# Two heads at a time for batch 0's maxima, and expert blocks of two halves with an expert each

## The diff under test

Three things. First, the maxima of batch 0 are made two heads at a time: four PSUM banks instead of two, and the matmuls of two heads, which lie in different row groups of the array, alternate. What was made for batch 2 ahead of the first slot (turn, projections, and the values of batch 1) is made inside the first slot, the maxima ahead are spread over the first ten pairs of steps as FIRST_MAXIMA says, the modulation rows are made four at once in column groups and stored a slot later, and their weights are loaded earlier. Second, an expert's share of the slots is rounded up to 64 instead of 128, so 39 blocks hold any split, and each block has two halves of 64 slots with an expert each. Gate, up and down matmuls are done per half of the output partitions; the weights of the second half's expert are copied to a fixed buffer by ScalarE (128 x 704 elements) and VectorE (96 x 512). Third, the gate is not gathered with the rows any more (a row is 256 elements instead of 512); it is multiplied onto the sums in the last stage.

```diff
-BLOCKS = (2 * T + EXPERTS * (P - 1)) // P
+GRAIN = 64
+GRAINS = (2 * T + EXPERTS * (GRAIN - 1)) // GRAIN
+SHARES = P // GRAIN
+BLOCKS = (GRAINS + SHARES - 1) // SHARES
...
-MOD_STEPS = (4, 6)
-FIRST = 16
+FIRST_MAXIMA = (1, 4, 2, 4, 2, 4, 2, 2, 2, 4)
...
-    h2_rows = nc.dram_tensor("h2_rows", (T, 2 * HID), F32, kind="Internal").ap()
+    h2_rows = nc.dram_tensor("h2_rows", (T, HID), F32, kind="Internal").ap()
...
+            with nc.sbuf_tensor("second_wgu", [P, 2, KC, 2 * INTER], F32) as second_wgu:
+                with nc.sbuf_tensor("second_wd", [P, 2, 2, HID], F32) as second_wd:
...
+        UNITS = SM + ST
...
+            pair = step // 2
+            first = HEADS + sum(FIRST_MAXIMA[:pair])
+            if pair < len(FIRST_MAXIMA):
+                return tuple(range(first, first + FIRST_MAXIMA[pair]))
+            return tuple(range(min(step + LEAD, BATCH * HEADS), min(step + LEAD + 2, BATCH * HEADS)))
...
+            sp.dma_start(wmod[:, :, 2 * HID:6 * HID], wmod_src[:, :, 2 * HID:6 * HID]).then_inc(wmod_rows_in, 16)
+            load_x(3)
...
-            def first_max_unit(i):
-                e, pair = first_head(i)
-                if i == 0:
-                    pe.wait_ge(head_q_done, 2)
-                after(pe, head_k_done, (1, 2, 3, 4)[i // 4])
-                after(pe, max_done, i - 1)
-                rows = slice(32 * (pair // 2), 32 * (pair // 2) + 32)
+            def first_maxima(i):
+
+                e = first_head(i)[0]
+                pe.wait_ge(head_q_done, 1 if i == 0 else 2)
+                pe.wait_ge(head_k_done, 2 if i == 0 else 4)
+                after(pe, max_done, i - 2)
                 for qt in range(TPB):
-                    mm = pe.matmul(SM[i % 2][:, qt * SEQ:(qt + 1) * SEQ], head_q[rows, e, qt * P:(qt + 1) * P],
-                                   head_k[pair % 2][rows, e, :], start=True, stop=True, tile_position=(32 * (pair // 2), 0))
-                mm.then_inc(psMax, 1)
+                    for n in (i, i + 1):
+                        pair = first_head(n)[1]
+                        rows = slice(32 * (pair // 2), 32 * (pair // 2) + 32)
+                        mm = pe.matmul(UNITS[n % 4][:, qt * SEQ:(qt + 1) * SEQ], head_q[rows, e, qt * P:(qt + 1) * P],
+                                       head_k[pair % 2][rows, e, :], start=True, stop=True, tile_position=(32 * (pair // 2), 0))
+                mm.then_inc(psMax, 2)
...
-            project_heads(head_wq, ST[0], psHeadQ)
             pe.wait_ge(wk_in, 16)
             project_heads(head_wk, ST[1], psHeadK)
-            pe.wait_ge(w_turned, 1)
+            pe.wait_ge(wq_scaled, 1)
+            project_heads(head_wq, ST[0], psHeadQ)
+            pe.wait_ge(w_turned, 2)
             project_q(0)
-            first_max_unit(0)
-            first_max_unit(1)
-            pe.wait_ge(w_turned, 2)
-            project_k(0)
-            for i in range(2, 6):
-                first_max_unit(i)
+            first_maxima(0)
+            project_k(0, tiles=(0,))
+            first_maxima(2)
+            project_k(0, tiles=(1,))
+            first_maxima(4)
             pe.wait_ge(cols_done, 3)
             turn_tokens(1, C)
-            project_q(1)
-            for i in range(6, 10):
-                first_max_unit(i)
+            first_maxima(6)
+            first_maxima(8)
+            project_q(1, tiles=(0,))
+            first_maxima(10)
+            project_q(1, tiles=(1,))
+            first_maxima(12)
+            first_maxima(14)
+            pe.wait_ge(hT_done, 4)
+            turn_maxima(0)
             project_k(1)
-            first_max_unit(10)
-            first_max_unit(11)
             pe.wait_ge(wv_in, 16)
             project_v(0, PV)
-            turn_tokens(2, C)
-            for i in range(12, HEADS):
-                first_max_unit(i)
-            project_q(2)
-            pe.wait_ge(hT_done, 6)
-            turn_maxima(0)
-            project_k(2)
-            pe.wait_ge(v_done, 1)
-            project_v(1, PV)
-            pe.wait_ge(q_lo, 4)
-            pe.wait_ge(k_lo, 4)
+
+            def beside_first_slot(h):
+
+                if h == 0:
+                    pe.wait_ge(m_lo, 1)
+                    turn_tokens(2, C)
+                    pe.wait_ge(v_done, 1)
+                    project_v(1, PV)
+                    project_q(2)
+                    project_k(2)
+                if h == 2:
+                    pe.wait_ge(k_lo, 6)
+                    project_v(2, B)
+                if h == 4:
+                    pe.wait_ge(wmod_rows_in, 16)
+                    modulation_rows()
+                if h == 5:
+                    pe.wait_ge(v_done, 3)
+                    turn_tokens(3, B)
+                if h == 6:
+                    weigh(0, 0)
+                if h == 9:
+                    project_k(3)
+                if h == 10:
+                    weigh(0, 1)
+                if h == 12:
+                    turn_maxima(1)
+                if h == 13:
+                    weigh(0, 2)
+                if h == 15:
+                    project_q(3)
...
-                        ahead_of = maxima_at(b * HEADS + h) + maxima_at(b * HEADS + h + 1)
+                        ahead_of = maxima_at(b * HEADS + h)
+                        beside = ahead_of[0:len(ahead_of) // 2 * 2][0:2]
                         for i in range(2):
                             for kt in range(TPB):
-                                for m in ahead_of[i:i + 1]:
+                                for m in beside[i:i + 1]:
                                     max_half(m // HEADS, m % HEADS, kt)
                                 score_half(b, h + i, kt)
+                    if h % 2 == 1:
+                        if b == 0:
+                            beside_first_slot(h - 1)
+                            beside_first_slot(h)
+                        for m in ahead_of[len(beside):]:
+                            max_unit(m)
+                    if b == 0:
...
+            FIRST_HALF, SECOND_HALF = slice(0, GRAIN), slice(GRAIN, P)
 
             def expand(n, u, e):
                 pe.wait_ge(hbT_done, HEAD + n + 1)
                 pe.wait_ge(hg_done, HEAD + n - 1)
+                pe.wait_ge(second_gu_done, n + 1)
                 for k in range(KC):
-                    mm = pe.matmul(GU[u][:, 0:2 * INTER], hbT[u][:, k, :],
-                                   wgu[:, k, ds(e, 1), :].rearrange("p o n -> p (o n)"), start=(k == 0), stop=(k == KC - 1))
+                    pe.matmul(GU[u][FIRST_HALF, 0:2 * INTER], hbT[u][:, k, FIRST_HALF],
+                              wgu[:, k, ds(e, 1), :].rearrange("p o n -> p (o n)"), start=(k == 0), stop=(k == KC - 1))
+                    mm = pe.matmul(GU[u][SECOND_HALF, 0:2 * INTER], hbT[u][:, k, SECOND_HALF], second_wgu[:, u, k, :],
+                                   start=(k == 0), stop=(k == KC - 1))
...
+                pe.wait_ge(second_wd_done, n + 1)
+                for k in range(2):
+                    pe.matmul(OUT[u][FIRST_HALF, 0:HID], hgT[u][:, k, FIRST_HALF],
+                              wd[:, k, ds(e, 1), :].rearrange("p o n -> p (o n)"), start=(k == 0), stop=(k == 1))
+                    mm = pe.matmul(OUT[u][SECOND_HALF, 0:HID], hgT[u][:, k, SECOND_HALF], second_wd[0:HPAD, u, k, :],
+                                   start=(k == 0), stop=(k == 1))
...
-            def body(n, r, left, batch):
-                u = r % 2
-                if left >= 1:
-                    e = expert(n + 1)
-                if left >= 2:
+            for n in range(BLOCKS):
+                u = n % 2
+                if n + 1 < BLOCKS:
+                    next_at_work = expert(n + 1)
+                if n + 2 < BLOCKS:
                     turn_rows(n + 2)
                 turn_product(n, u)
-                if left >= 1:
-                    expand(n + 1, 1 - u, e)
-                contract(n, u, expert(n))
-
-            blocks(pe, body)
+                if n + 1 < BLOCKS:
+                    expand(n + 1, 1 - u, next_at_work)
+                contract(n, u, at_work)
+                at_work = next_at_work
...
+            def copy_second_gu(n, e):
+                act.wait_ge(psGU, HEAD + n - 1)
+                act.activation(second_wgu[:, n % 2], wgu[:, :, ds(e, 1), :].rearrange("p k o n -> p k (o n)"), ACT.Copy
+                               ).then_inc(second_gu_done, 1)
...
+                    copy_second_gu(n + 2, e)
...
+            def copy_second_wd(n, e):
+                dve.wait_ge(psOut, HEAD + n - 1)
+                dve.tensor_copy(second_wd[0:HPAD, n % 2], wd[:, :, ds(e, 1), :].rearrange("p k o n -> p k (o n)")
+                                ).then_inc(second_wd_done, 1)
...
+                if left >= 1:
+                    e = second_expert(n + 1)
                 dve.wait_ge(psProd, HEAD + n + 1)
                 dve.wait_ge(psOut, HEAD + n - 1)
                 dve.tensor_copy(hgT[u][:], PROD[u][0:HPAD, 0:2 * P]).then_inc(hgT_done, 1)
```

(119 more changed lines are left out.)

204 lines of the change are left out of this document (94 added, 110 removed).

## The program it belongs to

```python
mod = (silu(c) @ wmod).reshape(8, 6, 1, 256)            # sa, ca, ga, sb, cb, gb
ga, gb = floor_of_magnitude(ga, 0.25), floor_of_magnitude(gb, 0.25)
h = layernorm(x) * (1 + ca) + sa                         # x: 8 batches x 256 tokens x 256
x = x + ga * attention(h)                                # 16 heads of 16, softmax over 256 keys
h = layernorm(x) * (1 + cb) + sb
# experts: softmax of |h @ cls * silu(h @ gate)|, the best 2 of 14 experts for every token
y = sum over the 2 chosen e of w_e * (silu(h @ wg_e) * (h @ wu_e)) @ wd_e     # inner width 176
z = silu(h @ sg) * (h @ su) @ sd                         # shared expert, inner width 352
x = x + gb * (y + z)
```

## Where the time went without the edit

| | |
|---|---|
| median of 3 executions | 445.46 us (444.49 to 448.38) |
| the profiled execution's own time | 447.26 us |
| its span | 445.3 us |
| TensorE matmul busy | 418.3 us (94%) |
| VectorE, ScalarE, GpSimd busy | 258.8, 175.1, 186.5 us |
| mean granted TensorE clock | 0.953 of full speed |
| TensorE busy in 262 to 425 us, where the expert blocks lie | 161.01 of 163 us |

### Its profile

How to read it: one execution, slowest core, us unless ns; L and a number is a source line. 1 busy time by engine, 2 the same in 40 slices (tenths; PEclk the granted TensorE clock), 3 DMA queues, 4 the chain that set the end, 5 groups by cost and what they waited for, 6 DMA issues and landing times.

```text
span 445.3 us, 7509 instructions
## 1 busy us (share of the span) xinstructions
PE 418.3 (94%) x2477; PEld 290.2 (65%) x2477; DVE 258.8 (58%) x570; ACT 175.1 (39%) x376; POOL 186.5 (42%) x201
## 2 busy tenths in 40 slices
PE   7979988999999998999989999999999999999876
PEld 7756754666676665566645465747777777777655
DVE  6834357877876868563544677732555565544343
ACT  2411144665665756473523432223434343322100
POOL 3331001505473516252000773070777777777300
PEclk9967689999999999998969999979999999999999
DMA  6364762352633434106601946651445544554196
GB/s 214 99 117 109 240 103 66 96 144 69 128 100 94 109 86 118 52 4 216 227 1 25 364 160 120 109 148 41 155 143 160 150 152 144 156 159 139 59 324 240
DMA packets 41465, 59.42 MB, mean 133 GB/s; under 512 B 5102, under 2 KB 35054, under 8 KB 41174
## 3 DMA queue, kind: packets, MB, share of 16 engines
q1 hardware_dynamic: 32534, 38.37, 32.1%
q0 software_dynamic: 5760, 17.70, 12.9%
q10 hardware_dynamic: 3136, 2.89, 1.9%
HBM read 33.87 MB, written 12.22 MB: 104 GB/s over the span
## 4 chain that ended last, share of the span: by engine, by line
PE 80%; DVE 12%; issue 3%; DMA 2%; ACT 1%; POOL 1%; SPq 1%; POOLq 0%; DVEq 0%; ACTq 0%
PE bank L828 12%; PE bank L476 9%; PE bank L843 9%; PE bank L755 8%; PE bank L538 6%; PE bank L576 5%; DVE mx L1137 5%; PE bank L770 4%; PE bank L604 3%; PE bank L526 3%; PE bank L879 2%; PE bank L505 2%; PE bank L562 2%; PE bank L836 2%; PE bank L818 2%
## 5 line engine op out<-in xcount | busy, mean ns | idle before, releaser
L931 ACT ACTIVATE probs<-bank 128x512 f32<-128x512 f32 x128 | 72.6, 597 | 57.5 <-PE bank L562 57.3
L1137 DVE TENSOR_REDUCE mx<-bank 128x2 f32<-128x512 f32 x112 | 74.0, 683 | 35.1 <-PE bank L538 34.6
L828 PE MATMUL bank<-wgu,hbT 128*128 x180 | 61.0, 462 | 0.0
L538 PE MATMUL bank<-kst,qst 48*128 48x256 f32 x224 | 48.9, 321 | 8.6 <-DVE mx L1137 8.0
L1586 POOL DMA_INDIRECT chosen<-ob,dest x45 | 44.9, 998 | 27.1 <-DVE ob L1452 16.2
L1578 POOL DMA_INDIRECT gathered<-h_rows,tok x45 | 44.6, 992 | 24.6 <-issue 13.4
L538 PEld LDWEIGHTS bank<-kst,qst 48*128 48x128 f32 x224 | 31.6, 185 | 32.7 <-issue 15.9
L562 PE MATMUL bank<-qst,kst 50*128 50x256 f32 x256 | 52.5, 320 | 0.0
L843 PE MATMUL bank<-wd,hgT 96*128 x180 | 46.4, 379 | 0.6 <-DVE hgT L1442 0.6
L1422 DVE TENSOR_TENSOR hg<-bsil,bank 128x176 f32<-128x176 f32 x45 | 15.2, 338 | 51.8 <-ACT bsil L1037 46.7
L843 PEld LDWEIGHTS bank<-wd,hgT 96*128 96x128 f32 x180 | 33.9, 189 | 12.8 <-issue 3.6
(11 more groups left out here) (198 smaller groups left out, 714.2 us busy)
## 6 DMA issues: line engine op xcount, KB each, us to landing
wgu<-in_wgu SPq DMA_DIRECT2D x2, 2464.0 KB
qst<-qk_hi SPq DMA_DIRECT2D x28, 128.0 KB, 3.1
kst<-qk_hi SPq DMA_DIRECT2D x28, 128.0 KB, 3.8
mod<-mod_scr SPq DMA_DIRECT2D x8, 384.0 KB, 3.8
wgu<-chosen SPq DMA_DIRECT2D x6, 512.0 KB, 8.4
wd<-in_wd SPq DMA_DIRECT2D x2, 1232.0 KB
h_rows<-h SPq DMA_DIRECT2D x8, 256.0 KB, 5.1
h_rows<-gates SPq DMA_DIRECT2D x8, 256.0 KB, 5.1
```

Of the source, the lines that this page charges most:

```text
L538: mm = pe.matmul(SM[e][:, qt * SEQ:(qt + 1) * SEQ], qst[b % STACKS][rows, pair, qt * P:qt * P + P], kst[b % STACKS][rows, pair, :], start= ...
L828: mm = pe.matmul(GU[u][:, 0:2 * INTER], hbT[u][:, k, :], wgu[:, k, ds(e, 1), :].rearrange("p o n -> p (o n)"), start=(k == 0), stop=(k == ...
L931: act.activation(probs[:, (g % 2) * 4 + j], ST[h % 2][:], ACT.Exp).then_inc(exp_done, 1)
L1137: dve.tensor_reduce(mx[b % 2][:, :, at], SM[e][:].rearrange("p (t k) -> p t k", t=TPB), AX.X, ALU.max).then_inc(max_done, 1)
```

## On the chip

Run time went down by 3.7%.

The changed kernel takes 432.31 us (median of 4, 426.62 to 436.79) against 446.92 us for the one before. The medians lie 14.6 us apart. The ratio is 0.963, with a 95% interval of 0.951 to 0.975, so the change makes the kernel 3.7% faster. Some executions of every kernel here run some per cent longer than its others at a lower mean clock; medians are over all executions, ratios leave these out. The profiled execution took 432.88 us, its span is 431.0 us and its mean granted clock 0.962.

The account below looks back on a forecast made before the run. The prediction took GpSimd and TensorE to be both full in the expert blocks, and TensorE to wait for maxima banks in the prologue. From 445.5 us it took 9 (experts) and 4 (prologue), added 1 (last stage): 433.5 us, range 424 to 444.

Parts of the forecast that it names:

- Two engines are full in the expert blocks, and GpSimd sets a floor of 2.5 us per block by the number of rows, not by their width: Expert blocks: GpSimd and TensorE both full; gather and scatter allow no block under about 2.5 us, halved row width notwithstanding.
- Six blocks fewer save 15.4 us: Expert blocks: six of 45 blocks are removed, at 2.57 us each, saving 15.4 us.
- The halves cost TensorE 0.15 us per block, 6 us in all: Expert blocks: half-width matmuls overlap short of perfectly on TensorE, adding 0.15 us per block, 6 us over 39 blocks.
- The copies of the second expert's weights fit beside the rest: Expert blocks: ScalarE's copy of 704 elements takes 0.8 us and fits in the block; VectorE's copy fits too.
- the block of 3.1 us: Rival, expert blocks: bad overlap and copies holding the chain give 121 us against 116, 452 us total; slower by over 1%: 0.10.
- The prologue gives 4 us: idle time at the banks closes, and batch 2's work only moves: Prologue: paired heads over four banks close most of TensorE's 4 us idle; batch 2's work moves to the first slot.
- The last stage adds about 1 us: Last stage: the extra multiplication and addition add about 1 us.

## Looking back

### Why the prediction was right in its time and wrong in its parts

The main cause of the measured gain is the prologue (all that lies ahead of the first exponential) with the first slot of attention. With the new prologue and first slot alone, and the experts as before, the kernel took 432.46 us, no more than the full change's 432.31; with the expert parts alone it took 447.6 us, ratio 0.993. The first exponential starts 20.2 us earlier (55.5 to 35.3 us). Of that, 6.7 us are work for batch 2 that only moved into the first slot: made ahead of it again, it costs 1.0 us by the start of the second slot. What stays is for the most part the clock: heads in pairs over four banks take away TensorE's waits for VectorE, and a long stretch at TensorE's lower clock goes with them. With two banks put back in the changed kernel the first exponential starts 12.1 us later (47.4 against 35.3 us) and the clock is at its lower level from 25.1 to 45.5 us. With four dummy transposes ahead of each pair of heads from the second on, which compute nothing, the same two banks kept the clock full, the first exponential came at 40.4 us and the kernel took 429.66 us instead of 439.74. So 7 of the 12 us are the clock, and at most 5 the waits, as the transposes are in these 5 too. What it is in the new order that keeps the clock up is not shown: with three transposes ahead of every single head the clock fell at 41.9 us, after TensorE had been busy for 7.00 of 7 us.

*Two engines are full in the expert blocks, and GpSimd sets a floor of 2.5 us per block by the number of rows, not by their width.* The second half is right: a gather of 256 elements per row takes 0.97 us, as one of 512 did. In the changed kernel the floor did not matter: GpSimd waits 0.75 us for VectorE before some scatters, and TensorE sets the pace. With blocks of whole width GpSimd is full again, a scatter every 2.57 us.

*Six blocks fewer save 15.4 us.* Nearly right. The 2.57 us of a block were the distance of two scatters; TensorE's blocks came every 2.50 us (109.9 us from the first silu to the last of 45), so six are worth 15.0 us. With 39 blocks of whole width the first to last silu took 96.0 us, 13.9 less.

*The halves cost TensorE 0.15 us per block, 6 us in all.* This term was mis-sized. A block takes 2.79 us instead of 2.49, so it is 0.30 us per block and 39 x 0.30 = 11.7 us (9.7 between the first and the last silu, where a few of the whole-width blocks took longer). The halves themselves overlap nearly perfectly (the matmuls of both start 0.01 us apart; the four steps of an expansion take 1.24 us instead of 1.18). Most of the cost lies at the borders: from the product's transposes to the expansion 0.31 us instead of 0.22, from the contraction to the next turn 0.96 instead of 0.87, and 0.06 between the turns. With the matmuls at whole width and all waits kept, both borders are back at 0.22 and 0.87. The Trainium skill, page "TensorEngine Tiling (Array Packing)", section "Key Properties", says that changing the tiling mode, not just the tile, drains TensorE; the trace agrees with about 0.09 us at each of the two borders in a block where the width changes. With the loss, the blocks gave 4.2 us and not 9, and in the time of the expert parts alone about 3.

*The copies of the second expert's weights fit beside the rest.* Right: ScalarE's took 0.78 us, as estimated, and with both copies kept and the halves taken away the block takes 2.49 us. So the block of 3.1 us, by which the change would have lost, did not come about.

*The prologue gives 4 us: idle time at the banks closes, and batch 2's work only moves.* This is the step that failed. The part on batch 2 is right: made early again, it put the first exponential 6.7 us later and slot 1 only 1.0 us later. But the sum counted TensorE's idle 4 us between 20 and 45 us and left out the clock of 0.73 granted in the same 25 us: before, TensorE spent 20.4 of the first 55 us at the lower of its two levels, 1.2 instead of 2.4 GHz, where a pair of heads takes 2.08 us instead of 1.14. The idle time itself hardly closed. Of the 4.0 us, 2.9 were waits for a maximum and 1.1 a wait for ScalarE; in the same stretch after it is 3.1 us, 2.10 of them one wait for the last maximum. Up to the last exponential the change gained 12.5 us. It would have been some 19 us, by an estimate: 3.3 were given back in slot 1, where VectorE has the gate rows beside the maxima (19.7 us busy of 24.3; this is read from the trace and wasn't tried by itself), and 3.4 in the last slot, where the low clock now lies. With the whole-width blocks, whose trace has only 3.4 us of low clock in the last slot, the exponentials of that slot start over 20.7 us as before and not over 24.1.

*The last stage adds about 1 us.* 2.1 us, for two VectorE operations of 0.69 and 0.68 us per batch instead of one.

By the traces the forecast had the experts 5 us too good, the prologue with attention 8.5 us too poor and the last stage 1 us too good. These nearly cancel, and so 433.5 us met the measured 432.31. The time was right by luck; the mechanism that brought most of the gain was not in the sum.

### What to carry to other kernels

Where a row shows TensorE busy at a granted clock of 0.73, more is to be gained than the idle time in it: price the stretch at full clock as well, since here that was worth 7 us and more where the idle time was worth 5 at most. Half-wide tiles run side by side nearly for free, but each change between whole and half width cost about 0.09 us, so in a loop of 2.5 us count the changes, not the matmuls. And a saving of one stage shows only in that stage: sum each stage from its first and last instruction, since wrong terms can give a right total.

### What the runs showed of the hardware

Added work kept the clock up; pauses by themselves did not decide it. In the kernel of two banks the clock fell at 25.1 us, after a marked wait of only 0.28 us and waits inside pairs of heads (1.50 and 1.77 us for what takes 1.14 without one); with 0.6 us of transposes per pair it stayed at its upper level through the whole prologue. But in the changed kernel a pause of 2.10 us before 31.0 us was not followed by a fall, and with three transposes ahead of every single head the clock fell at 41.9 us out of a stretch without a pause. The Trainium skill, page "TensorE: Matmul & The Clock Gate", Part 1, calls the lower rate the default that activity releases; the runs agree in that dummy work raised the granted clock from 0.50 to 1.00 between 25 and 45 us. Without that work TensorE was busy for 9.80 of the 10 us from 25 to 35 us, and the clock stayed at 0.50.

The low clock does not only go away, it moves. The changed kernel has none before its first exponential and 13.6 us of it at 190 to 204 us. Four executions of that one kernel had spans of 424.7, 429.8, 431.0 and 434.9 us at mean granted clocks of 0.973, 0.963, 0.962 and 0.956: most of the spread between executions of this kernel goes with the clock.

Two heads whose operands lie in different row groups of 32 rows cost TensorE as much as one: 8 matmul records of two heads take 1.13 us, 4 records of one head 1.13 us. The matmuls of the two heads need not alternate for it: in the kernel before, where one head's four follow the other's, the 8 records take 1.14 us when no wait lies between them.
